# Second counts ahead of exponentials in narrow places, row maxima of two chunks kept apart, and the wait for the masks moved from VectorE to TensorE

## The diff under test

NARROW is 8 tiles. When place j + 1 has at most 8 blocks of 128 columns, ScalarE's list of a stage begins with the k = 2 counts of place j and the k = 1 counts of place j + 1, ahead of all exponentials. The evacuation of a second chunk no longer takes the first chunk's maximum as an operand, nor waits for it; a new function, larger, takes the larger of the two once for the four heads, and GpSimd's fold waits for that. The wait for the masks goes from VectorE, ahead of its go signal, to TensorE.

```diff
+NARROW = TILES // 2
...
+    double = [sum(c == 2 for c in chunks[:p]) for p in range(N + 1)]
...
                     if kb == 0:
+                        pe.wait_ge(sm["mask"], REP * (p + 1))
                         pe.wait_ge(sm["go"], p + 1)
...
                     first = REP if searching(j) else 0
+                    if searching(j + 1) and blocks[j + 1] <= NARROW:
+                        first += REP
                     todo = list(units[j])
...
-                    link(gp.tensor_scalar(rest, mx[:, p % 4, chunks[p] - 1, :], -1.0, None, ALU.mult))
+                    if chunks[p] == 2:
+                        pool.wait_ge(sm["top"], double[p + 1])
+                    link(gp.tensor_scalar(rest, mx[:, p % 4, 0, :], -1.0, None, ALU.mult))
...
-                        if c:
-                            dve.wait_ge(sm["evac"], n)
-                        else:
+                        if c == 0:
...
-                                        mx[:, p % 4, 0, h:h + 1] if c else None, ALU.add, ALU.max,
+                                        None, ALU.add, ALU.max,
                                         accum_out=mx[:, p % 4, c, h:h + 1]).then_inc(sm["evac"], 1)
+
+                def larger(p):
+                    dve.wait_ge(sm["evac"], chunk_no[p, REP - 1, 1] + 1)
+                    v.tensor_tensor(mx[:, p % 4, 0, :], mx[:, p % 4, 0, :], mx[:, p % 4, 1, :], ALU.max).then_inc(sm["top"], 1)
...
+                    if here(j + 2) and chunks[j + 2] == 2:
+                        larger(j + 2)
                     if searching(j):
                         choose(j)
...
                     if here(j):
-                        dve.wait_ge(sm["mask"], REP * (j + 1))
                         v.memset(fb[:, 7:8], 0.0).then_inc(sm["go"], 1)
```

More of the change, by code:

```diff
@@ L758, in phase_b @@
         psum = b.psum
-        sm = semaphores(nc, ctx, "fill rs evac sign t1 t2 df sel key dk bad flagged flg mask go st ex pv ot otr norm mf "
+        sm = semaphores(nc, ctx, "fill rs evac sign t1 t2 df sel key dk top bad flagged flg mask go st ex pv ot otr norm mf "
                         "vchain pchain", "b")
```

## The program it belongs to

```python
draft = einsum('bhqd,bhkd->bhqk', qr, kr) + causal      # rotary q and k, head size 32
_, idx = top_k(draft, max(min(2048, 128), 2048 - int(2048 * 0.9)))   # 205 per row
scores = draft / sqrt(32) + mask_of(idx)                # all else masked
out = softmax(scores) @ v
x = x + out @ Wo.T
```

## Baseline

| | before |
|---|---|
| median of 3 runs | 4355.48 us (4354.16 to 4358.87) |
| the profiled execution | 4352.74 us, span 4351.0 us |
| TensorE, matmul | 3364.8 us busy, 77% |
| VectorE | 3187.2 us busy, 73% |
| ScalarE | 2688.8 us busy, 62% |
| GpSimd | 1989.4 us busy, 46% |
| TensorE clock granted, mean | 0.888 of full speed |

### Profiler output for the unedited kernel

The page is one execution under the profiler, slowest core; times in us unless marked ns, Lnnn a source line. Parts: engine busy times, 40 slices in busy tenths (PEclk is TensorE's granted clock), DMA queues, the critical chain, the costliest instruction groups (busy, mean ns, idle before and its releaser), DMA issues. The chain is left out here.

```text
span 4351.0 us, 55631 instructions
## 1 busy us (share of the span) xinstructions
PE 3364.8 (77%) x15624; PEld 1559.5 (36%) x15864; DVE 3187.2 (73%) x6121; ACT 2688.8 (62%) x4577; POOL 1989.4 (46%) x5916
## 2 busy tenths in 40 slices
PE   7999936886787567887875678988657888886997
PEld 3444412332333233333332233333323333433444
DVE  4667657888887488888875888888568888882333
ACT  1222237887687478886875688888567888882111
POOL 1222236554356565544665455456565455572000
PEclk9999968988899689898987789999868999998998
DMA  3112120000010010001001000010010000002221
GB/s 110 62 70 71 58 57 15 9 9 9 6 23 15 20 26 10 9 9 19 13 15 31 12 12 9 7 22 12 21 28 12 9 9 9 10 17 82 77 78 44
DMA packets 221755, 123.99 MB, mean 28 GB/s; under 512 B 188164, under 2 KB 206852, under 8 KB 221316
## 3 DMA queue, kind: packets, MB, share of 16 engines
q1 hardware_dynamic: 221316, 119.36, 9.7%
HBM read 76.28 MB, written 42.99 MB: 27 GB/s over the span
## 5 line engine op out<-in xcount | busy, mean ns | idle before, releaser
L898 PE MATMUL banks<-pT,v_sb 128*65 128x512 f32 x2176 | 1182.6, 627 | 37.2 <-ACT oT L1002 35.9
L987 ACT ACTIVATE pT<-banks 128x512 f32<-128x512 f32 x1088 | 636.9, 592 | 648.0 <-PE banks L870 642.1
L846 PE MATMUL banks<-k_sb,q_sb 128*128 128x512 bf16 (+3 forms) x1188 | 475.7, 401 | 329.6 <-DVE sc L1151 295.3
L1174 DVE MAX8 near<-keys 128x8 f32<-128x256 f32 (+14 forms) x480 | 653.4, 1361 | 16.5
L978 ACT ACTIVATE junk<-sc,t_all 128x256 fp8e4<-128x256 f32 (+14 forms) x480 | 599.2, 1249 | 33.8 <-DVE sc L1151 31.9
L978 ACT ACTIVATE junk<-sc,tiny 128x256 fp8e4<-128x256 f32 (+14 forms) x480 | 595.5, 1246 | 36.4 <-DVE sc L1159 36.1
L978 ACT ACTIVATE junk<-sc,tt 128x256 fp8e4<-128x256 f32 (+14 forms) x480 | 598.5, 1247 | 2.8 <-POOL tt L1043 2.0
L848 PE MATMUL banks<-k_sb,q_sb 96*128 96x512 bf16 (+3 forms) x1280 | 502.7, 403 | 76.5 <-DVE sc L1151 70.9
L1151 DVE TENSOR_SCALAR_CACHE_REDUCE sc<-banks 128x1024 f32<-128x1024 f32 (+7 forms) x512 | 500.9, 979 | 55.6 <-PE banks L851 28.6
L1159 DVE TENSOR_SCALAR sc<-sc,tt 128x256 f32<-128x256 f32 (+14 forms) x480 | 360.6, 814 | 232.4 <-POOL tt L1064 232.2
L864 PE MATMUL banks<-q_sb,k_sb 128*128 128x512 bf16 x940 | 382.9, 407 | 131.4 <-DVE fb L1328 114.2
(11 more groups left out here) (248 smaller groups left out, 5070.1 us busy)
## 6 DMA issues: line engine op xcount, KB each, us to landing
q_sb<-scratch_qk SPq DMA_DIRECT2D x896, 32.0 KB, 1.9
scratch_qk<-parts SPq DMA_DIRECT2D x16, 960.0 KB, 3.7
a_x<-in_x SPq DMA_DIRECT2D x16, 512.0 KB, 4.2
scratch_x<-a_x SPq DMA_DIRECT2D x16, 512.0 KB, 2.9
scratch_attn<-o_sb SPq DMA_DIRECT2D x128, 64.0 KB, 1.6
c_xn<-scratch_attn SPq DMA_DIRECT2D x16, 512.0 KB, 3.7
c_x<-scratch_x SPq DMA_DIRECT2D x16, 512.0 KB, 4.6
out<-c_x SPq DMA_DIRECT2D x16, 512.0 KB, 2.6
```

The source lines that it names most:

```text
L846: nc.tensor.matmul(r_slot(n)[:, j:j + wj], q_sb[:, p % QS, 0, h, :], k_sb[:, group[p] % 2, 0, col:col + wj], start=True, stop=False)
L898: nc.tensor.matmul(psum[0:VP, 6, :], v_sb[:, group[p] % 2, kb, :], pT[:, n % PTS, :], start=(kb == 0), stop=(kb == blocks[p] - 1)).then_in ...
L987: nc.scalar.activation(pT[:, tn % PTS, :], psum[:, 4 + n % 2, :], ACT.Exp, scale=SCALE)\
L1174: v.max(near[:, h, :], z).then_inc(sm["key"], 1)
```

## On the chip

Change in run time: -2.8%.

The changed kernel takes 4234.88 us (median of 4 runs, 4231.90 to 4235.49) against 4354.82 us before; the ratio is 0.9722 with a 95% interval of 0.9705 to 0.9739, so it is faster by 2.8%, some 121 us by the ratio (the medians differ by 119.9 us). The range of the prediction (4215 to 4345) holds it; the sum of 80 us was a third too small.

What follows compares the result with a forecast made beforehand. The prediction took VectorE's standstill for the second threshold in narrow places as the main limit, VectorE being busiest in wide ones. 70 - 15 + 15 + 10 = 80 us less gave 4275 us, between 4215 and 4345.

Steps and rivals of the forecast that it cites:

- Which wait was attacked: VectorE's wait before the differences for GpSimd's second threshold, 232.2 us in 84 waits, its largest, was to shrink.
- the term that was mis-sized: Narrow places, widths 256 and 384: second counts behind the third counts save 60% of about 121 us, 70 us.
- the wider narrow places: Narrow places wider than 384: little gain, as eight counts then stand ahead of the first exponential.
- a charge of 15 us: Wider narrow places: counts ahead of exponentials may delay TensorE and the next third counts; 15 us taken off the gain.
- 55 us forecast for the counts: Narrow places: the order of the counts on ScalarE, 70 us gained less 15 us charged, is worth 55 us.
- The way to the other side: 56 narrow stages: delayed exponentials starve TensorE by 2.5 us each, 140 us, kernel at about 4415 us; slower: chance 0.08.
- The maxima of two chunks: VectorE's second chunks: 49 us saved, 19 us for 64 new maxima; of net 30 us about 15 on the path.
- The go signal: VectorE's wait ahead of it, 36.6 us in 72 times; TensorE now waits for the same masks, so 10 us gained.

## Review

### Why the prediction was right in direction and a third too small

**The main cause.** The kernel got 121 us faster (ratio 0.9722), and 98 us of it come from one part: in narrow places (up to 1024 columns of scores) ScalarE's four second counts stand ahead of the exponentials. With that edit alone the kernel took 4255.55 us against 4357.11 us (ratio 0.9775, 0.9756 to 0.9794, from which the 98 us are taken). ScalarE counts a place's scores against a threshold three times; after the second count GpSimd works out the second threshold, which VectorE subtracts from the scores. Before, ScalarE worked through a fixed list in which the second counts were dealt out between exponentials; in a stage that counts width 256, four counts of 0.5 us each were spread over 8.6 us, the first behind an exponential that had waited 5.57 us for TensorE. GpSimd's second threshold, and VectorE's difference behind it, waited for the last of them. After, the four run back to back in 2.0 us.

The Trainium skill, "TensorE: Matmul & The Clock Gate", section "Architectural detail: the array is 16× 32×32, not 1× 128×128", says that ScalarE's queue is a strict first in, first out. The trace agrees: the first count had its threshold at 1422.8 us and started at 1425.96 us, behind an exponential that TensorE had held up until 1425.47 us.

**Which wait was attacked: right.** The prediction took VectorE's wait for the second threshold, 232.2 us over the span, as what the change would shorten. It fell to 107.9 us with the whole change and to 87.1 us with the counts alone.

**How much of it would go: the term that was mis-sized.** The prediction took 70 us from the stages of width 256 and 384, and said that the wider narrow places should give little. The first half held: with the counts alone the wait at widths 256 and 384 fell from 114.8 to 45.4 us, 69 us. The second half failed: at widths 512 to 1024 it fell from 88.7 to 12.3 us, 76 us more. Those waits are short for one stage (88.7 us in 40 stages, 2.2 us each), but nearly all of them went. The stage lengths bear this out where the order of work climbs from narrow to wide places, and not where it descends. Taken by the place whose threshold a stage waits for, with the counts alone the stages of widths 256 and 384 got 57.9 us shorter. Those of widths 512 to 1024 got 48.7 us shorter on the way up, but 7.6 us longer on the way down, although 25.4 us of the wait went there too. So "little" was right for the way down and wrong for the way up.

**What the delayed exponentials would cost: a charge of 15 us, nearer to 42.** With the counts alone the wait for the second threshold lost 145.1 us and the profiled span 103.3 us. The 41.8 us between are what four other waits of VectorE gained: that for the next stage's third counts, which the prediction named, 17.2 us, and those for TensorE's results (scores, transposed output, flags of the fall back) 24.6 us. TensorE's wait for exponentials rose from 6.0 to 58.9 us, nearly all of it on the way down; there the exponentials of a stage belong to a place two tiles wider than the one whose counts go ahead. That this width is the reason was not tried by itself. Gain and charge were both taken too small, and the two errors partly cancel: 55 us forecast for the counts, 98 us measured. That the total lay inside the range owes something to this.

**The way to the other side: real, but in wide places.** The prediction feared that delayed exponentials would starve TensorE in the narrow stages, at 2.5 us each. In narrow places the starving was there (58.9 us of TensorE's waits, not 140), but it did not decide. With the counts ahead in all places the kernel took 4397.15 us, 40 us more than before: the stages of tiles 9 to 15 (places wider than 1152) lost 153.5 us, TensorE waited 223.8 us for exponentials, and VectorE's wait for scores rose from 17.3 to 153.9 us. There VectorE had hardly waited for the second threshold at all (about 29 us over all widths above 1024), so there was little to gain. Of the two bounds that were run, the one at 8 tiles makes the change a gain. It need not be the best: taken by the place whose threshold is waited for, the wide stages lost 131.9 us on the way down and 12.8 us on the way up, and widths 1152 to 1536 on the way up got 26.1 us shorter. A bound by direction was not tried.

**The maxima of two chunks: 15 us forecast, 21 us measured** (ratio 0.9951, 0.9935 to 0.9966, with this part alone). The size per operation was too small, and the share that counts too large. The operand and the wait together cost 0.27 us for each of 256 second chunks (0.21 us until it starts, 0.06 us in it), not 0.19 us: the next evacuation also overlaps the 0.08 us read of the accumulator, which it had stood behind. A new maximum took 0.145 us, where the prediction had put 0.3 us without a row for it. Net of the new maxima about 60 us of VectorE's time went, not 30, and a third of it reached the kernel's time, not half. Most of it came back as longer waits for the second threshold and the third counts (24.9 us and 31.8 us more), while the idle time ahead of the go signal fell by 20 us.

**The go signal: 10 us forecast, nothing measured** (ratio 1.0000, 0.9991 to 1.0008, with this part alone). The step that failed was to read 36.6 us of idle time put down to the masks as the wait that was to be moved. VectorE's idle time ahead of the go signal was 110.8 us before and 110.4 us with that wait gone; in the changed kernel it is 90.7 us, but so it is, at 90.8 us, with the maxima alone. Just ahead of the go signal stands the fall back's read of a flag into a register with the branch on it, which the change keeps; that this is what the time is spent on was not tried by itself.

**The rim of the narrow places.** The stages of tiles 7 and 8 got 14.4 us longer with the counts alone. Of this 11.9 us lie in the four stages in which, on the way down, the counts of tile 7 already go ahead while the exponentials are still those of tile 9. In these four TensorE waited 17.7 us for exponentials (0.8 us before) and VectorE 12.3 us for scores and flags (nothing before), as it does in the wide places when the counts go ahead there. What stays open is the rest of the 23.4 us that these tiles lose with the whole change; 7.8 us of it lie in the stages of tile 8 on the way up, which the maxima alone also make 7.2 us longer, and why they do is not shown.

### What to carry to other kernels

On an engine that works through its list in order, look not at how long the entries ahead of a critical short operation take, but at what those entries wait for: 2 us of counts took 8.6 us because exponentials between them waited for TensorE. Move the short operation ahead where another engine waits for its result, and check what then waits for the entries behind it: where hardly any wait for the result was left to save (29 us), the same move lost 153 us, though ScalarE's list had idle time enough there (383.7 of the 642.1 us that it waited for TensorE ahead of exponentials). And count all stages with a small wait, not just the few with the largest: half of the wait that went lay in stages that waited about 2 us each.

### What the runs showed of the hardware that was not expected

A wait of VectorE on its own accumulator result, plus that result as operand of the next evacuation, cost 0.27 us per operation (the two were not separated): the next evacuation started 0.21 us behind the read of the accumulator instead of with it, and took 1.28 instead of 1.22 us at 1024 columns (351 against 284 ns at 128). The wait for its own masks, by contrast, cost VectorE nothing that could be measured: with it moved to TensorE the ratio was 1.0000 (0.9991 to 1.0008).
